# Raw weights in buffers of their own, set-up sums in other PSUM banks, and a new order of loads in a four-layer graph kernel

**Profiler page.** One profiled execution on the slowest core, in us unless ns is written; L12 is line 12 of the kernel. 1 busy time (PEld: TensorE's weight loads), 2 busy tenths in 40 slices (PEclk: granted clock), 3 DMA queues, 4 the chain that ended last, 5 costly groups with the idle time before them and its releaser, 6 DMA issues.

```text
span 890.0 us, 18561 instructions
## 1 busy us (share of the span) xinstructions
PE 860.2 (97%) x6638; PEld 828.5 (93%) x6638; DVE 739.1 (83%) x2263; ACT 678.8 (76%) x1351; POOL 656.3 (74%) x758
## 2 busy tenths in 40 slices
PE   6999999999999999999999999999999999989985
PEld 5889999999999999999999999999999999988985
DVE  4867888888889988888988888898888889867597
ACT  4656778778887778788787878878778887666775
POOL 4866767777887767887777788777778877676865
PEclk7899999999999999999999999999999999999999
DMA  7210222121222211122221112222111223211111
GB/s 210 86 36 25 83 72 84 63 69 52 69 84 84 85 60 63 46 84 84 84 83 61 62 47 83 84 84 84 60 59 50 85 84 96 71 36 60 49 49 47
DMA packets 73213, 63.58 MB, mean 71 GB/s; under 512 B 4386, under 2 KB 64546, under 8 KB 73122
## 3 DMA queue, kind: packets, MB, share of 16 engines
q1 hardware_dynamic: 73122, 62.41, 21.5%
HBM read 37.23 MB, written 25.17 MB: 70 GB/s over the span
## 4 chain that ended last, share of the span: by engine, by line
PE 77%; DVE 7%; ACT 5%; DMA 5%; POOL 3%; issue 2%; SPq 0%; ACTq 0%; DVEq 0%; POOLq 0%
PE ps L390 59%; PE ps L512 8%; PE ps L578 4%; PE ps L587 4%; DMA raw_WT<-h_blocks 1%; PE ps L521 1%; DMA raw_W<-in_W1T_dram 1%; ACT cur L658 1%; DMA hid<-blocks 1%; DVE stats L937 1%; DMA h_blocks<-raw_WT 1%; POOL op_low L1117 1%; PE ps L619 1%; ACT op_high L720 1%; POOL big_low L1117 1%
## 5 line engine op out<-in xcount | busy, mean ns | idle before, releaser
L1117 POOL TENSOR_TENSOR rows_low<-cur,rows_high 128x512 fp32r<-128x512 f32 x128 | 154.1, 1204 | 66.0 <-ACT rows_high L675 58.7
L1198 POOL TENSOR_TENSOR small<-small,minus_half 128x2 f32<-128x2 f32 x160 | 111.1, 695 | 75.5 <-DVE small L946 73.9
L720 ACT ACTIVATE op_high<-ps 128x512 fp32r<-128x512 f32 x160 | 94.8, 593 | 92.8 <-PE ps L587 61.6
L1117 POOL TENSOR_TENSOR op_low<-hid,op_high 128x512 fp32r<-128x512 f32 x96 | 123.6, 1293 | 16.0 <-ACT op_high L682 14.6
L908 DVE TENSOR_TENSOR op_low<-ps,op_high 128x512 fp32r<-128x512 f32 x160 | 106.6, 668 | 21.5 <-ACT op_high L720 21.1
L658 ACT ACTIVATE cur<-tmp,small 128x256 f32<-128x256 f32 x128 | 69.9, 594 | 12.1 <-DVE small L955 12.0
L730 ACT ACTIVATE hid<-ps,c_t 128x256 f32<-128x256 f32 x128 | 53.5, 470 | 24.9 <-PE ps L390 24.7
L937 DVE BATCH_NORM_STATS2 stats<-tmp 128x6 f32<-128x256 f32 x192 | 71.1, 413 | 0.2
L682 ACT ACTIVATE op_high<-hid 128x512 fp32r<-128x512 f32 x96 | 60.6, 633 | 11.5 <-DVE hid L980 9.8
L1117 POOL TENSOR_TENSOR big_low<-hid,big_high 128x512 fp32r<-128x512 f32 x32 | 41.3, 1290 | 33.5 <-ACT big_high L698 33.4
L675 ACT ACTIVATE rows_high<-cur 128x512 fp32r<-128x512 f32 x96 | 61.7, 643 | 1.9
(11 more groups left out here) (193 smaller groups left out, 3103.2 us busy)
## 6 DMA issues: line engine op xcount, KB each, us to landing
adj<-in_adjT_dram SPq DMA_DIRECT2D x32, 256.0 KB, 3.1
cur<-in_x_dram SPq DMA_DIRECT2D x32, 256.0 KB, 3.1
blocks<-hid SPq DMA_DIRECT2D x32, 256.0 KB, 2.1
hid<-blocks SPq DMA_DIRECT2D x32, 256.0 KB, 2.8
out_dram<-hid SPq DMA_DIRECT2D x32, 256.0 KB, 2.4
h_blocks<-raw_W SPq DMA_DIRECT2D x16, 256.0 KB, 2.0
raw_W<-h_blocks SPq DMA_DIRECT2D x16, 256.0 KB, 2.8
h_blocks<-fourth SPq DMA_DIRECT2D x8, 256.0 KB, 2.1
```

What stands on the lines that cost most here:

```text
L720: nc.scalar.activation(op[q][0][:, :, :], bank[q][0], ACT.Copy).then_inc(sc_done[q], 1)
L1117: return nc.gpsimd.tensor_tensor(dst, whole, f32(high), ALU.subtract)
L1198: nc.gpsimd.tensor_tensor(col(q, RS), mv(q)[:, :, 1], minus_half[:, :], ALU.pow)\
```

**Starting point.**

| what | value |
|---|---|
| median of 3 executions | 890.04 us (887.67 to 893.32) |
| the profiled execution | 892.4 us, its span 890.0 us |
| TensorE (PE) busy | 860.2 us, 97% |
| VectorE (DVE), ScalarE (ACT), GpSimd (POOL) busy | 739.1, 678.8, 656.3 us |
| moved in the first of 40 slices (22 us) | 210 GB/s |
| moved over the whole span, mean | 71 GB/s |

**Task.**

```python
# hg(v, W, b): H = adj != 0; w = adj's first row
#   D = 1 / (H w);  B = 1 / column sums of H;  D * (H @ (B * (H^T @ (v W^T)))) + b
h = layer_norm(relu(hg(x, W1, b1)), gamma, beta)        # 512 hidden features
x = _layernorm(x + hg(h, W2, b2) + x)
y = relu(adj @ (x @ C1) + c1); y = relu(adj @ (y @ C2) + c2)
x = _layernorm(x + adj @ (y @ C3) + c3)
agg = adj @ x / max(sum(adj), 1e-6)
x = _layernorm(x + relu(concat(x, agg) @ W^T))
s = (x @ w) @ a
A = exp(leaky(8 * tanh((s_i + s_j) / 8))) * A_shape      # A_shape is adj
A = A / sum(A) * sum(A_shape)
out = _layernorm(x + A @ x @ w)
```

**Patch.**

- The raw C1, C2, C3 and w get buffers of their own; the first residual step of a lane (`x_and_bias`) no longer waits for a weight's split.
- The sums for W2 and beta go to the second bank of lane 0, those for WT and v to the second bank of lane 1, after these lanes' first hidden halves (`Upre1`) have been read; lane 3's first product no longer waits for them. The first `X1` product of lanes 0 and 1 does.
- The buffer `fourth` is gone: the turned blocks of hidden rows of lanes 0 and 1 lie in the halves of raw_W1, those of lanes 2 and 3 in raw_W2, and they come back to the place that they left from.
- b2 and c3 are loaded once and broadcast over the row tiles when read.
- Order of loads: adj 0, x 0, W1, adj 1, x 1, gamma, beta, b1, W2, adj 2, x 2, adj 3, x 3, b2, and then the rest (before: W2, beta, adj 1, gamma, adj 0, x 0, x 1, b1, a, W1, C1, c1, b2, C3, w, C2, a row of w, adj 2, x 2, adj 3, x 3, WT, c3, c2).
- The opening stretch of each engine's list of turns is laid out anew; the rest of the lists is the same, and so is the arithmetic.

```diff
@@ -18,9 +18,9 @@
-ONCE_SP = """dW2, dbet, dgam, db1, da, dW1, dC1, dc1, db2, dC3, dw, dC2, dw0, dWT, dc3, dc2"""
-TURNS_SP = """w w a1 w a0 x0 x1 w w w w w w w w w w a2 x2 a3 x3 w w w H0 G0 H1 G1 H2 G2 t0 b0 a0 t1 b1 H3 G3 x0 o0 a1 t2
-    b2 H0 G0 x1 t3 o1 b3 a2 H1 G1 x2 t0 o2 b0 a3 H2 G2 x3 t1 o3 b1 a0 H3 G3 x0 t2 o0 b2 a1 H0 G0 x1 t3 o1 b3 a2
+ONCE_SP = """dW1, dgam, dbet, db1, dW2, db2, dc1, dC1, dC2, dc2, dc3, dC3, dWT, dw0, da, dw"""
+TURNS_SP = """a0 x0 w a1 x1 w w w w a2 x2 a3 x3 w w w w w w w w w w w H0 G0 H1 G1 H2 G2 H3 G3 t0 b0 t1 b1 a0 x0 a1 o0 t2
+    b2 x1 o1 H0 G0 t3 b3 a2 H1 G1 x2 t0 o2 b0 a3 H2 G2 x3 t1 o3 b1 a0 H3 G3 x0 t2 o0 b2 a1 H0 G0 x1 t3 o1 b3 a2
...
@@ -29,8 +29,8 @@
-TURNS_PE = """ww00000011 0w0221w101 0121002221 3210010020 0100312002 0011211230 0101011033 1130113220 0220011221
-    1122333020 1232302011 0011330223 3222330330 0112330031 3122112200 1330033300 1001122300 1102023322
+TURNS_PE = """001101000w 2201w12123 30221w2001 1102022113 20w0302013 1010130031 1010210021 2131133002 0003312120
+    1121200220 0122333113 1001302000 2302332201 0103320103 3122112200 1330033300 1001122300 1102023322
...
@@ -44,9 +44,9 @@
-ONCE_SC = """W1h, C1h, C3h, C2h, WTh, wh"""
-TURNS_SC = """00000ww10w 11w2011002 23ww102231 0211331002 2200012000 3011210011 0031202111 0000303320 1122112301
-    0022003012 1110113322 0320203312 1031133101 2322212200 3310313100 2321022002 1230333233 1100210202
+ONCE_SC = """W1h, C1h, C2h, C3h, WTh, wh"""
+TURNS_SC = """0000w10111 1202122302 w3w002w333 1210212102 w1w2003011 0013220110 0313011321 0000232101 1120000102
+    2303211113 1000130030 2220110123 0011332010 2232212200 3310313100 2321022002 1230333233 1100210202
...
@@ -60,9 +60,9 @@
-ONCE_DV = """gh, wcol, bb, W1l, centre, W2h, b2half, W2l, cWT, wsub, va, vs, vrow, vsum, vc"""
-TURNS_DV = """w00ww0000w ww110ww020 02000111ww 1ww31ww3w2 2212011210 0101202220 2120113133 3102000001 0022203210
-    0000013301 1011121103 3030001032 0001111131 0000213130 3222322120 1011031212 1010021232 2202111132
+ONCE_DV = """W1l, gh, b2half, wcol, centre, W2h, W2l, bb, wsub, va, cWT, vs, vrow, vsum, vc"""
+TURNS_DV = """0011ww0000 1111220103 w003w2222w 0w0w012112 ww22112021 ww32133300 020111w3w1 ww02223120 3333130000
+    0021001113 1101100000 3012303011 3111012000 1002100302 2122200010 1121101101 0023000222 2201211123
...
@@ -79,8 +79,8 @@
-TURNS_GP = """0000w1110w w221123w00 220w333031 0101022011 2001021210 0001121203 3000121300 1132322133 1100122301
-    2203033210 0221123301 2331010032 1133223001 2300212110 3220033011 2301132322 1033110012 2301220303
+TURNS_GP = """0000111122 22301w2w33 w330011022 10w012w120 0211013300 0132110020 3021131010 0020031223 1111130022
+    0220303320 0221123301 2331010032 1133223001 2300212110 3220033011 2301132322 1033110012 2301220303
...
@@ -159,12 +159,12 @@
         WTp = pair("WT", [P, 2 * T, F])
         wp = pair("w3", [P, T, F + 2])
         w_row = sb("w_row", [P, F])
-        v_row = sb("v_row", [P, F])
+        v_row = w_row
         v_mean = sb("v_mean", [P, 1])
         b1_t = sb("b1_t", [P, FH])
         bb_t = sb("bb_t", [P, F])
-        b2_t = sb("b2_t", [P, T, F])
-        c3_t = sb("c3_t", [P, T, F])
+        b2_t = sb("b2_t", [P, F])
+        c3_t = sb("c3_t", [P, F])
         ident = sb("ident", [P, P])
         ones = sb("ones", [P, P])
         minus_half = sb("minus_half", [P, T])
@@ -249,16 +249,15 @@
         raw_W1 = sb("raw_W1", [P, T, FH])[:, :, :]
         raw_W2 = sb("raw_W2", [P, TH, F])[:, :, :]
         halves = sb("halves", [P, TH, 2])
-        fourth = sb("fourth", [P, TH, F])[:, :, :]
         w2_columns = sb("w2_columns", [P, 2, T])
         raw_WT = sb("raw_WT", [P, 2 * T, F])[:, :, :]
-        raw_C = [tmp[n][:, :, :] for n in range(3)]
-        raw_w = tmp[3][:, :, :]
+        raw_C = [sb(f"raw_C{n + 1}", [P, T, F])[:, :, :] for n in range(3)]
+        raw_w = sb("raw_w", [P, T, F])[:, :, :]
         HIDDEN, HALVED, WHOLE = range(3)
         eps_sum = {HIDDEN: FH * EPS_LN, HALVED: F * EPS_LN / 4, WHOLE: F * EPS_LN}

-        wa_scratch = hid[LANES - 1][:, 0:T, :]
-        h_turned = [v.rearrange("p a b -> p (a b)")[:, 0:FH] for v in (raw_W1, fourth, raw_W2, raw_WT)]
+        wa_scratch = raw_C[0]
+        h_turned = [v.rearrange("p a b -> p (a b)")[:, i * FH:(i + 1) * FH] for v in (raw_W1, raw_W2) for i in range(2)]
         h_scratch = per_lane(lambda q: nc.dram_tensor(f"h_blocks{q}", [P, FH], F32).ap())
         h0_T = [bank[q][0].rearrange("p t f -> p (t f)").rearrange("p (k n) -> p k n", k=TH) for q in range(LANES)]
         x3_left = [[v[:, :, 0:P] for v in rows[q]] for q in range(LANES)], [[v[:, :, P + 1:2 * P + 1] for v in rows[q]]
@@ -272,7 +271,7 @@
                                    .rearrange("p (t k n) -> p t k n", t=T, k=T) for v in K[q]])
         x2_parts = per_lane(lambda q: [v.rearrange("p t k (a b) -> p (t k) a b", a=S) for v in x2_T[q]])
         h_parts = [[v[:, :, P:2 * P].rearrange("p k (a b) -> p k a b", a=S) for v in big[q]] for q in range(LANES)]
-        h_crossed = [v.rearrange("p a b -> p (a b)")[:, FH:2 * FH] for v in (raw_W1, fourth, raw_W2, raw_WT)]
+        h_crossed = h_turned
         h_home = [h_crossed[q].rearrange("p (a k b) -> p k a b", a=S, b=B) for q in range(LANES)]
         x2_home = per_lane(lambda q: crossed[q].rearrange("p (a c b) -> p c a b", a=S, b=B))

@@ -325,12 +324,6 @@
                 sp.dma_start(raw_w[0:P - 1, 1, :], w[P + 1:2 * P, :]).then_inc(loaded["w"], 16)
                 sp.dma_start(raw_w[P - 1:P, 1, :], w[P:P + 1, :]).then_inc(loaded["w"], 16)

-            def load_twice(name, dst, src):
-                def step():
-                    for t in range(T):
-                        sp.dma_start(dst[:, t, :], src).then_inc(loaded[name], 16)
-                return step
-
             def store(q, it):
                 sp.wait_ge(*after("out", q, it))
                 sp.dma_start(rows_of(out, q, it), hid[q][:, 0:T, :]).then_inc(stored[q], 16)
@@ -359,10 +352,10 @@
             once = {
                 "dW1": load("W1", raw_W1, tiles(W1T, T)), "db1": load("b1", b1_t[:, :], over_rows(b1, FH)),
                 "dW2": load("W2", raw_W2, tiles(W2T, TH)), "dgam": load("gam", gam[:, :], gamma),
-                "dbet": load("bet", bet[:, :], beta), "db2": load_twice("b2", b2_t, over_rows(b2, F)),
+                "dbet": load("bet", bet[:, :], beta), "db2": load("b2", b2_t[:, :], over_rows(b2, F)),
                 "dC1": load("C1", raw_C[0], tiles(C1, T)), "dc1": load("c1", c1_t[:, :], c1),
                 "dC2": load("C2", raw_C[1], tiles(C2, T)), "dc2": load("c2", c2_t[:, :], c2),
-                "dC3": load("C3", raw_C[2], tiles(C3, T)), "dc3": load_twice("c3", c3_t, over_rows(c3, F)),
+                "dC3": load("C3", raw_C[2], tiles(C3, T)), "dc3": load("c3", c3_t[:, :], over_rows(c3, F)),
                 "dWT": load("WT", raw_WT, tiles(WT, 2 * T)), "dw": load_w, "dw0": load("w_row", w_row[:, :], over_rows(w[P, :], F)),
                 "da": load("a", a_t[:, :], over_rows(a, F))}
             for turn in names(TURNS_SP):
@@ -400,6 +393,9 @@

                 def start(q, it):
                     weights_split(it, *weights)
+                    if name == "X1" and it.first and q in (0, 1):
+                        for bank_read in ((centred, bb_set) if q == 0 else (wt_centred, v_laid)):
+                            pe.wait_ge(bank_read, 1)
                     for step in first_waits:
                         pe.wait_ge(*after(step, q, it))
                     product(dst_of(q), left(q), right(q), T, cols, passes=high, stop=False).then_inc(pe_done[q], 1)
@@ -410,11 +406,12 @@
                 return {name + "a": start, name: end}

             def w2_sums():
+                pe.wait_ge(*after("Upre1", 0, Round(0)))
                 pe.wait_ge(halves_set, 1)
                 pe.wait_ge(loaded["W2"], 16)
                 for m in range(T):
                     for k in range(TH):
-                        last = nc.tensor.matmul(ps[3][:, 0, 2 * m:2 * m + 2], raw_W2[:, k, m * P:(m + 1) * P],
+                        last = nc.tensor.matmul(ps[0][:, 1, 2 * m:2 * m + 2], raw_W2[:, k, m * P:(m + 1) * P],
                                                 halves[:, k, :], start=(k == 0), stop=(k == TH - 1))
                 last.then_inc(w2_summed, 1)

@@ -423,26 +420,24 @@
                 pe.wait_ge(w2_columns_set, 1)
                 for s in range(2):
                     for t in range(T):
-                        last = nc.tensor.transpose(ps[3][:, s, t * P:(t + 1) * P],
+                        last = nc.tensor.transpose(ps[0][:, 1, s * F + t * P:s * F + (t + 1) * P],
                                                    w2_columns[:, s, t:t + 1].to_broadcast([P, P]), ident[:, :])
                 last.then_inc(w2_turned, 1)

             def wt_sums():
-                pe.wait_ge(centred, 1)
-                pe.wait_ge(bb_set, 1)
+                pe.wait_ge(*after("Upre1", 1, Round(0)))
```

(61 more changed lines are left out.)

**Predicted.** TensorE was taken to set the time from about 40 us, so only the opening could change. An earlier start of 3.5 us plus 2.8 us of wait, less a little behind VectorE, gave some 5.5 us: 884.5 us, range 879 to 890.

**Outcome.** Run time went down by 0.69%.

The changed kernel takes 885.43 us (median of 10 runs, 881.32 to 886.91) where the kernel before takes 890.9 us beside it (887.5 to 893.72): a ratio of 0.9931, 95% interval 0.9914 to 0.9948. So it is faster by 0.7 to 0.8%, some 6 us.

What follows compares the result with a forecast made beforehand.

Steps and rivals of the forecast that it cites:

- The change can only win or lose in the opening: Whole kernel: from about 40 us TensorE sets the time, busy all of 400 to 500 us, and that part is untouched.
- Adj 0 about 3.5 us earlier, W1 near 7 us: First loads: 0.79 MB fewer ahead of adj 0 starts lane 0 about 3.5 us earlier; W1 lands near 7 us.
- The 2.8 us wait for VectorE goes: Lane 0's product with the low part: without W2's centring in front, most of TensorE's 2.8 us wait goes.
- Lane 0's first layer should end 6 to 7 us earlier: Opening, lane 0: with earlier data and most of the wait for VectorE gone, its first layer ends 6 to 7 us earlier.
- the sum of 5.5 us: Total gain forecast from the opening: 3.5 + 2.8 us, less a little lost behind VectorE, some 5.5 us.
- A TensorE that pauses less gets its full clock before 33 us; that could add 2 to 3 us: Opening: fewer TensorE pauses may bring the full clock before 33 us, possibly adding 2 to 3 us.
- VectorE can give about the 6.3 us that it idled, not more: Opening: VectorE idled 6.3 us between 10 and 30 us, has the same set-up to do, and can give about that.
- The other side: Opening: later W2 and sums in lane 0's bank hold up four lanes, stagger worsens, VectorE's backlog stays; time 894 us.

**Why the prediction was right, and where it was not.**

The prediction was 884.5 us with a range of 879 to 890, and within 1% as the likeliest case; measured were 885.43 us and a ratio of 0.9931 (0.9914 to 0.9948). The main cause of the outcome: the first adjacency, W1 and the adjacencies of lanes 2 and 3 land earlier (near 3.5, 7.2, 13.1 and 14.6 us instead of 7.0, 14.1, 23.9 and 25.3; lane 1's lands later, near 7.8 instead of 5.4), and the lists of the engines were laid out for just that order; the lists shorten the time that TensorE spends at the half clock, and the early data keep that from coming back as waiting. Two swaps show that it takes both. With only the order of the loads put back, the changed kernel took 890.75 us, 1.000 of before (0.9987 to 1.0013). With only the new order of loads in the kernel before, it took 897.03 us, 1.0064 (1.0040 to 1.0087). The traces show it up to the third store of a lane's result, before which TensorE starts the same 1102 matrix instructions in all four (times in us, one profiled execution each):

| kernel | product with W2 starts, lanes 0, 1, 2, 3 | third store | TensorE busy until then | idle until then |
|---|---|---|---|---|
| before | 29.76, 46.81, 54.41, 101.72 | 168.93 | 156.1 | 12.8 |
| new lists, old loads | 38.22, 46.33, 50.22, 80.16 | 167.53 | 150.0 | 17.5 |
| old lists, new loads | 35.50, 53.62, 61.32, 108.63 | 176.10 | 156.3 | 19.8 |
| both (the changed kernel) | 31.61, 39.72, 43.58, 73.53 | 160.91 | 150.0 | 10.9 |

The new lists take 6.1 to 6.3 us off TensorE's busy time under either order of loads, by less of it at the half clock (from 10 to 30 us the granted clock is 0.67 before and 0.86 in the changed kernel). The new loads take 6.6 us of waiting off under the new lists and add 7.0 us under the old ones, whose TensorE list begins with the sums of W2 and waited 8.19 us for W2. So the lead of 8.0 us at the third store is 6.1 us of busy time and 1.9 us of idle time. Under the new lists the later data move all four lanes by 6.6 us alike, and the third store by as much. How early a lane gets there decides nothing by itself: with the new lists and old loads lanes 1 to 3 are 0.5, 4.2 and 21.6 us ahead of the kernel before, and the time is the same.

- **"The change can only win or lose in the opening": right.** From 400 to 500 us TensorE is busy 100 of 100 us at full clock in both kernels. The lead is 8.0 us at the third store (160.91 instead of 168.93 us), 9.0 at the twelfth, and 8.2 at the end of the profiled execution.
- **"Adj 0 about 3.5 us earlier, W1 near 7 us": right.** They are read at 3.58 instead of 6.92 us, and at 7.22 instead of 14.12 us. Dividing the bytes ahead in the queue by 0.2 MB per us was good enough (the 0.79 MB fewer ahead of adj 0 make 3.9 us by it, the prediction took 3.5, and 3.3 were measured).
- **"The 2.8 us wait for VectorE goes": right in itself, but another came.** The product with the low part follows at once (18.27 us). In its place TensorE waits 4.2 us between the first products of lanes 0 and 1 (7.5 to 11.7 us), for the parts of lane 1's adjacency, which VectorE reads at 7.98 us, and at the end of them for a GpSimd step that took 1.18 us where it took 0.20 before.
- **"Lane 0's first layer should end 6 to 7 us earlier": wrong, and the term on which the sum stood.** Lane 0's products with W1 are done at 20.1 instead of 24.5 us, but its product with W2 starts at 31.61 instead of 29.76 us. VectorE's split of W2 ends at 31.5 us instead of 22.3, because the sums and the centring of W2 now stand behind lane 0's products with W1 in the lists; it is not that W2 is loaded ninth, for with W2 loaded first lane 0's product with it started at 32.95 us, no earlier. What the kernel won is the lead of all lanes at the third store, 6.1 us of it shorter busy time, which the sum left out. That the sum of 5.5 us met the measured 5.5 is luck: its term, lane 0's lead, was gone by 31.6 us, and another made up for it.
- **"A TensorE that pauses less gets its full clock before 33 us; that could add 2 to 3 us": the rise was right (15.7 us), the size too small (6.1 us of busy time until the third store), and "add" the wrong word.** The clock is not a gain beside the others: the new lists alone took the same 6 us off the busy time and left the kernel at 1.000 of before. With the waits of the kernel before filled with products of ones, the clock was full from 13 to 23 us and the first two lanes' products were done 3.6 us earlier, yet the kernel took 1.0008 of before (0.9995 to 1.0021). VectorE stood 2.63 us (0.91 without the filling) for adj 2, which its list wanted ahead of lane 0's second hidden half. The filling did not reach the stretch from 26 to 32 us, where the clock was at half (0.50) again, so what that costs is not shown. As far as these runs show, a faster TensorE wins only where the next data are there. The Trainium skill, "TensorE: Matmul & The Clock Gate", Part 1, says that the throttled rate is the default and activity releases it. This case's traces agree: in the changed kernel the granted clock is 0.50 behind the pause from 7.5 to 11.7 us, and 1.00 from 15.7 us on, behind products without a pause.
- **"VectorE can give about the 6.3 us that it idled, not more": fair.** Between 10 and 30 us it is busy 15.7 instead of 13.7 us, and from 30 to 40 us 10.0 of 10; that is where TensorE is idle 2.1 us.
- **The other side (the later W2 and the sums in lane 0's bank hold the lanes up, 894 us): half of it is real.** Lane 0 does lose its lead at its product with W2, but by the place of W2's sums and centring in the lists and not by the later load: W2 lands near 12.3 us (4.6 before) and its sums begin at 20.13 us, without a wait in front of them. The later load does cost where the sums stand at the head of TensorE's list, as the 897.03 us show. Loading W2 first in the changed kernel did not help: 885.71 us against 882.54 us beside it, though these intervals overlap (0.9934 to 0.9973, 0.9904 to 0.9942).

Not settled: how much the separate buffers and the other banks are worth by themselves (they are what permits the new lists; this was not tried alone), how much of the loads' part is lane 0's and W1's earlier data and how much that of lanes 2 and 3, and why the changed kernel with 8 products of ones in its 4.2 us pause measured 880.69 us, 0.9882 (0.9863 to 0.9901), when its profile shows no earlier lane in the opening.

**What to carry to other kernels.**

Where engines run fixed lists, the order of the loads and the lists are one design: changed apart they gave 0 and +0.64%, together -0.7%. Judge an opening at a mark that lies behind it for all lanes, as the third store here, and split the time until then into busy and idle of the busiest engine. A single lane misleads both ways: lane 0's lead was lost while the kernel gained, and lane 3's lead of 21.6 us under the new lists alone gained nothing. Before a low clock is blamed, fill the pauses with products whose results are not used, and see in the trace which stretch they really covered: if the time stays, look for the step in some list that waits for another lane's data.

**What the runs showed of the hardware.**

A short GpSimd instruction can last until the VectorE instruction beside it ends. Rows of VectorE, then of GpSimd, in the changed kernel:

```profile
8.92 2.29 DVE L780 TENSOR_TENSOR W1T_low<-raw_W,W1T_high 128x1024 fp32r<-128x1024 f32 x1
```

```profile
8.87 1.27 POOL L1105 TENSOR_TENSOR aT_low<-adj,aT_high 128x512 fp32r<-128x512 f32 x1 [0.44 <-ACT aT_high L655]
10.10 1.18 POOL L1105 TENSOR_TENSOR inv_count_low<-small,inv_count_high 128x2 fp32r<-128x2 f32 x1
```

The split of W1 took 1.23 us in the kernel before, where it began first (15.21 us) and the GpSimd split beside it, of 128x512 elements, took 1.80 us instead of some 1.29; here GpSimd began first and VectorE's split took 2.29 us. The tiny subtraction on 128x2 elements, 0.20 us before, took 1.18 us and ended only as VectorE's split did, and ScalarE's next step for lane 1 waited 1.23 us for it. The Trainium skill, "GPSIMD Engine Reference", Specifications, lists the SBUF interfaces as shared with VectorE, with contention when VectorE's instruction has two SBUF inputs; that fits these rows. The product of w and a shows the same: on VectorE it took 2.28 us before, beside a GpSimd split of 128x1024 elements that had begun first, and 0.65 us after, where it began first (42.22 us) and a GpSimd instruction that began at 42.38 us took 1.05 us instead of some 0.70. And it was on the path: VectorE's split of W2, which lane 0's product with W2 waits for, took 1.22 us before and 2.16 us after, with GpSimd splits beside it.
